# Two feed-forwards of a four-layer float32 network in chunks of 128 inner columns, with per-row gates on three mixed chunks

**Profile.** One profiled execution on the slowest core, in us unless ns is written; L12 is line 12 of the kernel. 1 busy time (PEld: TensorE's weight loads), 2 busy tenths in 40 slices (PEclk: granted clock), 3 DMA queues, 4 the chain that ended last, 5 costly groups with the idle time before them and its releaser, 6 DMA issues. The chain is left out here.

```text
span 2715.3 us, 48100 instructions
## 1 busy us (share of the span) xinstructions
PE 2497.8 (92%) x17004; PEld 2002.9 (74%) x17004; DVE 1741.4 (64%) x3450; ACT 1309.3 (48%) x2700; POOL 478.1 (18%) x638
## 2 busy tenths in 40 slices
PE   6999999999999898999999997999978897999898
PEld 5978889788898776666666665888877686666676
DVE  6666566675666566666666665666665456777676
ACT  3554545545455435556555554333344132777333
POOL 2011010110101013122222210122222023220111
PEclk9999999999999898999999999899989688999899
DMA  2000000000000001011000000111110100100111
GB/s 61 17 4 15 8 15 15 4 15 14 9 0 0 29 22 40 22 26 26 19 19 21 17 17 13 35 46 46 46 31 5 54 0 21 33 20 19 33 32 31
DMA packets 38795, 61.38 MB, mean 23 GB/s; under 512 B 9348, under 2 KB 23092, under 8 KB 37492
## 3 DMA queue, kind: packets, MB, share of 16 engines
q1 hardware_dynamic: 38660, 59.57, 7.8%
HBM read 45.53 MB, written 1.05 MB: 17 GB/s over the span
## 5 line engine op out<-in xcount | busy, mean ns | idle before, releaser
L163 PE MATMUL PS<-XTH,WH 128*128 128x512 f32 (+1 forms) x688 | 277.6, 403 | 19.0 <-DVE QTL L690 11.3
L376 DVE TENSOR_REDUCE negmax<-PS 128x1 f32<-128x1024 f32 x128 | 156.7, 1224 | 205.8 <-PE PS L272 205.8
L163 PE MATMUL PS<-XTL,WH 128*128 128x512 f32 (+1 forms) x688 | 274.8, 399 | 0.0
L163 PE MATMUL PS<-XTH,WL 128*128 128x512 f32 (+1 forms) x688 | 274.0, 398 | 0.0
L356 ACT ACTIVATE PTH<-PS 128x512 fp32r<-128x512 f32 x256 | 139.1, 596 | 248.4 <-PE PS L289 248.4
L1912 DVE COPY PT<-PS 128x512 f32<-128x512 f32 (+3 forms) x176 | 93.9, 533 | 217.6 <-PE PS L1992 216.7
L919 ACT ACTIVATE SIG<-PS 128x512 f32<-128x512 f32 (+1 forms) x140 | 83.5, 597 | 263.3 <-PE PS L163 263.3
L999 DVE SCALAR_TENSOR_TENSOR X<-PS,G,X 128x256 f32<-128x256 f32 x496 | 204.9, 475 | 1.7 <-PE PS L163 1.7
L388 DVE TENSOR_TENSOR PTL<-PS,PTH 128x512 fp32r<-128x512 f32 x256 | 163.8, 682 | 11.9 <-ACT PTH L356 11.9
L163 PE MATMUL PS<-DH,HH 128*128 128x256 f32 (+1 forms) x560 | 159.5, 285 | 6.8 <-DVE HL L986 6.8
L163 PEld LDWEIGHTS PS<-XTH,WH 128*128 128x128 f32 (+1 forms) x688 | 124.3, 181 | 56.2 <-DVE QTL L690 14.7
(11 more groups left out here) (309 smaller groups left out, 7203.2 us busy)
## 6 DMA issues: line engine op xcount, KB each, us to landing
raw<-f_wgu SPq DMA_DIRECT2D x34, 256.0 KB
raw<-a_w SPq DMA_DIRECT2D x8, 1024.0 KB, 5.0
raw<-f_wgu SPq DMA_DIRECT2D x28, 176.0 KB
rawd<-f_wd SPq DMA_DIRECT2D x34, 128.0 KB
rawo<-a_wo SPq DMA_DIRECT2D x16, 256.0 KB, 2.6
CH<-QH SPq DMA_DIRECT2D x32, 128.0 KB, 2.3
CL<-QL SPq DMA_DIRECT2D x32, 128.0 KB, 2.3
raw<-a_w SPq DMA_DIRECT2D x8, 384.0 KB, 3.1
```

What stands on the lines that cost most here:

```text
L163: mm = nc.tensor.matmul(out, a[la], b[rb], start=start and n == 0, stop=stop and n == len(parts) - 1)
L376: nc.vector.tensor_reduce(c.negmax[:, n % RING:n % RING + 1], unit_scores(c, p, n), AX.X, ALU.max, negate=True).then_inc(s.max, 1)
```

**Starting point.**

| what | value |
|---|---|
| time, median of 3 (lowest to highest) | 2713.25 us (2712.65 to 2714.1) |
| the profiled execution: its own time, its span | 2717.09 us, 2715.3 us |
| mean granted clock of TensorE, share of full speed | 0.961 |
| TensorE matmuls busy | 2497.8 us (92%) |
| VectorE busy | 1741.4 us (64%) |
| ScalarE busy | 1309.3 us (48%) |
| GpSimd busy | 478.1 us (18%) |
| layer 0's feed-forward, first to last activation of the gate product | 947.61 to 1009.67 us |
| layer 3's feed-forward, first to last activation of the gate product | 2539.09 to 2702.35 us |

**Computes.**

```python
# layer 0: W = (wq - 128) * scale[:, None]; x [1024, 256], 704 inner columns
gate = silu(qlinear(x, wq_gate, s_gate))
up = qlinear(x, wq_up, s_up)
x = x_in + qlinear(gate * up, wq_down, s_down)

# layer 3
scores = sigmoid(X @ gate_w.T)                       # [T, 8]
_, idx = top_k(scores + router_bias, 2)
w = take_along_axis(scores, idx); w = w / clip(sum(w), 1e-12)
gate_full = zeros((T, 8)).at[arange(T)[:, None], idx].set(w)
h1 = einsum('td,edh->eth', X, W1)                    # h = 176 for each expert
h3 = einsum('td,edh->eth', X, W3)
y = einsum('eth,ehd->etd', silu(h1) * h3, W2)
out = einsum('etd,te->td', y, gate_full)
shared = (silu(X @ sw1.T) * (X @ sw3.T)) @ sw2.T     # 352 inner columns
x = x_in + out + shared
```

**Change tried.** The chunks of layer 0 are 6 of 128 columns (768, the last 64 filled with weights that are zero after dequantisation). Those of layer 3 are 14 of 128: 8 with the first 128 columns of one expert each, 3 with the other 48 columns of all the experts in a row (384), and 3 of the shared expert (352 and 32 of zeros). A mixed chunk has columns of more than one expert, so its gates cannot be applied per token after the down product; VectorE multiplies the up product by a tile GB, one gate per inner column and token. GB is made by TensorE: the gates are transposed (eight transposes at unit 0) and spread over the inner columns by a plain float32 product with a 0/1 matrix (two of 512 columns at units 2, 4 and 6), and ScalarE copies them out. The gates on the residual additions of mixed and shared chunks are 1. Beside that, in all four feed-forwards the activation waits for the gate half alone (a semaphore of its own, `gt`); the feed-forwards of layers 0, 2 and 3 are unrolled in place of looped, that of layer 1 keeps its loop; and the final store is three DMAs, of four, two and two tiles of 128 tokens.

```diff
--- before.py
+++ after.py
@@ -45,10 +45,10 @@
 PAD = 32
-F0_I, F0_C, ZERO_POINT = 88, 8, 128.0
+F0_I, F0_C, F0_H, ZERO_POINT = 128, 6, 704, 128.0
 F1_I, F1_E, F1_S, F1_K = 128, 32, 2, 6
 F2_I, F2_E, F2_K, F2_R, LORA_SCALE = 128, 8, 2, 16, 2.0
-F3_I, F3_E, F3_K, F3_SPLIT, F3_S = 88, 8, 2, 2, 4
+F3_I, F3_E, F3_K, F3_H, F3_M, F3_S = 128, 8, 2, 176, 3, 3
 class Space:
@@ -795,7 +795,8 @@
 FFN_SEMS = ("raw0 raw1 deq wh wl gu sig h hh hl down acc xres "
-            "lg lmax lsub lexp lsum lrec lpr ltop ltops lrep lsel gsum grec gate fold foldw lora small sentinel")
+            "lg lmax lsub lexp lsum lrec lpr ltop ltops lrep lsel gsum grec gate fold foldw lora small sentinel "
+            "gt half gturn gtd gb gbd")
 def ffn(nc, c, A, name, f):
@@ -833,6 +834,10 @@
         TOP = A.take("TOP", [P, NT, 8])
         G = A.take("G", [P, C, NT])
         BIAS = A.take("BIAS", [P, E])
+    if f.mixed:
+        GP, GT = A.take("GP", [P, NT, 2 * PAD]), A.take("GT", [2 * PAD, T])
+        SEL, GB = A.take("SEL", [2 * PAD, f.mixed, P]), A.take("GB", [P, f.mixed, T])
     if folded:
         WE = A.take("WE", [P, C, GU + D])
         LO = A.take("LO", [F2_R, C, 3 * D + P])
@@ -852,10 +857,29 @@
         bufs.SGU, bufs.SD = SGU, SD
     if f.router:
         bufs.RW, bufs.BIAS = RW, BIAS
+    if f.mixed:
+        bufs.SEL = SEL
     if folded:
         bufs.LO, bufs.GL, bufs.WE = LO, GL, WE
     small = f.small(bufs)
     n_small = len(small)
+    def pairs_of_chunks(engine, body):
+        if f.unrolled:
+            for i in range(C // 2 - 1):
+                body(i)
+        else:
+            with engine.Fori(0, C // 2 - 1) as i:
+                body(i)
+    def is_mixed(n):
+        return f.mixed and E <= n // 2 < E + f.mixed
+    def gate_chunk(n):
+        return n // 2 - 1 if f.mixed and n in (2, 4, 6) else None
     with nc.Block(name) as block:
         @block.sync
@@ -872,16 +896,20 @@
                 for b in range(2):
                     load(b, b)
-                with sp.Fori(0, C // 2 - 1) as i:
+                def reload(i):
                     for b in range(2):
                         sp.wait_ge(s.deq if f.quant else s.wl, 2 * (2 * i + b + 1))
                         load(b, 2 * i + 2 + b)
+                pairs_of_chunks(sp, reload)
                 for sem in (s.raw0, s.raw1):
                     sp.wait_ge(sem, 32 * (C // 2))
             if f.out is not None:
-                sp.wait_ge(s.acc, CREDIT + per_unit * (2 * C + 1))
-                sp.dma_start(f.out, c.X[:, :, :]).then_inc(f.stored, 16)
-                sp.wait_ge(f.stored, 16)
+                for t, n, quarters in ((0, 4, 4), (4, 2, 6), (6, 2, 8)):
+                    sp.wait_ge(s.acc, CREDIT + per_unit * (2 * C - 1) + per_unit * quarters // 4)
+                    sp.dma_start(f.out[:, t:t + n, :], c.X[:, t:t + n, :]).then_inc(f.stored, 16)
+                sp.wait_ge(f.stored, 48)
         @block.gpsimd
         def _(pool):
@@ -893,9 +921,12 @@
             for b in range(2):
                 split_low(b, b)
-            with pool.Fori(0, C // 2 - 1) as i:
+            def split_pair(i):
                 for b in range(2):
                     split_low(b, 2 * i + 2 + b)
+            pairs_of_chunks(pool, split_pair)
         @block.scalar
         def _(act):
@@ -915,7 +946,7 @@
             def unit(n, k, e):
-                act.wait_ge(s.gu, n + 1)
+                act.wait_ge(s.gt, n + 1)
                 nc.scalar.activation(SIG[0:I, k % 2, :], c.PS[0:I, k % 2, :], f.act).then_inc(s.sig, 1)
                 act.wait_ge(s.h, CREDIT + n + 1)
                 nc.scalar.activation(HH[0:I, k % 2, :], HF[0:I, k % 2, :], ACT.Copy).then_inc(s.hh, 1)
@@ -930,15 +961,29 @@
                 split_high(b, b, (None, 1))
             unit(0, 0, 0)
+            def gates_out(n):
+                if f.mixed and n == 0:
+                    for h in range(2):
+                        act.wait_ge(s.gturn, h + 1)
+                        nc.scalar.activation(GT[:, h * HALF:(h + 1) * HALF], c.PS[0:2 * PAD, 6 + h, :],
+                                             ACT.Copy).then_inc(s.gtd, 1)
+                j = gate_chunk(n)
+                if j is not None:
+                    for h in range(2):
+                        act.wait_ge(s.gb, 2 * j + h + 1)
+                        nc.scalar.activation(GB[:, j, h * HALF:(h + 1) * HALF], c.PS[:, 6 + h, :], ACT.Copy).then_inc(s.gbd, 1)
             def step(i, more):
                 for k in range(4):
                     if more or k < 3:
                         unit(4 * i + k + 1, k + 1, 2 * i + (k + 1) // 2)
+                    if f.unrolled:
+                        gates_out(4 * i + k)
                     if more and k % 2 == 1:
                         split_high(k // 2, 2 * i + 2 + k // 2, (4 * i + k + 1, i + 2))
-            with act.Fori(0, C // 2 - 1) as i:
-                step(i, True)
+            pairs_of_chunks(act, lambda i: step(i, True))
             step(C // 2 - 1, False)
         def fold_vector(dve):
@@ -976,12 +1021,22 @@
                 fold_vector(dve)
             if f.router:
                 f.router_vector(dve, nc, c, s, RW=RW, RWH=RWH, RWL=RWL, EX=EX, SC=SC, PR=PR, RP=RP, LM=LM, LS=LS, LR=LR, GS=GS,
-                                TOP=TOP, G=G, BIAS=BIAS, E=E, K=K, C=C, n_small=n_small)
+                                TOP=TOP, G=G, GP=GP if f.mixed else None, BIAS=BIAS, E=E, K=K, C=C, n_small=n_small)
             def product(n, k, e):
-                dve.wait_ge(s.sig, n + 1)
-                nc.vector.tensor_tensor(HF[0:I, k % 2, :], c.PS[0:I, 2 + k % 2, :], SIG[0:I, k % 2, :],
-                                        ALU.mult).then_inc(s.h, 1)
+                dve.wait_ge(s.gu, n + 1)
+                if is_mixed(n) if f.unrolled else False:
+                    j = n // 2 - E
+                    dve.wait_ge(s.gbd, 2 * (j + 1))
+                    nc.vector.tensor_tensor(HF[:, k % 2, :], c.PS[:, 2 + k % 2, :], GB[:, j, k % 2 * HALF:(k % 2 + 1) * HALF],
+                                            ALU.mult).then_inc(s.half, 1)
+                    dve.wait_ge(s.half, n - 2 * E + 1)
+                    dve.wait_ge(s.sig, n + 1)
+                    nc.vector.tensor_tensor(HF[:, k % 2, :], HF[:, k % 2, :], SIG[:, k % 2, :], ALU.mult).then_inc(s.h, 1)
+                else:
+                    dve.wait_ge(s.sig, n + 1)
+                    nc.vector.tensor_tensor(HF[0:I, k % 2, :], c.PS[0:I, 2 + k % 2, :], SIG[0:I, k % 2, :],
+                                            ALU.mult).then_inc(s.h, 1)
                 dve.wait_ge(s.hh, n + 1)
                 nc.vector.tensor_tensor(HL[0:I, k % 2, :], HF[0:I, k % 2, :], HH[0:I, k % 2, :].bitcast(F32),
                                         ALU.subtract).then_inc(s.hl, 1)
@@ -1016,8 +1071,7 @@
                         dve.wait_ge(s.wl, 2 * (2 * i + 1 + k // 2))
                         dequant(k // 2, 2 * i + 2 + k // 2, i + 2)
-            with dve.Fori(0, C // 2 - 1) as i:
-                step(i, True)
+            pairs_of_chunks(dve, lambda i: step(i, True))
             step(C // 2 - 1, False)
         @block.tensor
@@ -1058,10 +1112,34 @@
                              WL[b][:, :].rearrange("p (k m i) -> p k m i", k=KT, m=2)[:, :, m, :], c.XTH, c.XTL,
                              [((slice(None), kk, slice(None)), (slice(None), kk, slice(hf * HALF, (hf + 1) * HALF)))
                               for kk in range(KT)])
-                mm.then_inc(s.gu, 1)
+                    mm.then_inc((s.gt, s.gu)[m], 1)
+            def spread_gates(n):
+                if f.mixed and n == 0:
+                    pe.wait_ge(s.gate, f.gate_incs)
+                    for h in range(2):
+                        for t in range(4):
+                            mm = nc.tensor.transpose(c.PS[0:2 * PAD, 6 + h, t * P:(t + 1) * P], GP[:, 4 * h + t, :],
+                                                     c.ident[:, :])
+                        mm.then_inc(s.gturn, 1)
+                j = gate_chunk(n)
+                if j is not None:
+                    pe.wait_ge(s.gtd, 2)
+                    pe.wait_ge(s.acc, CREDIT + per_unit * (n + 1))
+                    for h in range(2):
+                        g = slice(h * PAD, (h + 1) * PAD)
+                        nc.tensor.matmul(c.PS[:, 6 + h, :], SEL[g, j, :], GT[g, h * HALF:(h + 1) * HALF],
+                                         start=True, stop=True).then_inc(s.gb, 1)
             def down(n, k):
                 b, hf = (k // 2) % 2, k % 2
+                if f.unrolled:
+                    spread_gates(n)
+                    if n == 1 and f.mixed:
+                        pe.wait_ge(s.gtd, 2)
+                    if n >= 1 and gate_chunk(n - 1) is not None:
+                        pe.wait_ge(s.gbd, 2 * gate_chunk(n - 1) + 2)
                 pe.wait_ge(s.hl, n + 1)
                 pe.wait_ge(s.acc, CREDIT + per_unit * n)
                 if f.router and k < 2:
```

(59 more changed lines are left out.)

**Forecast.** TensorE was taken as the limit in the first and last feed-forward, with time set by the number of chunks. The terms -16.5 -49.7 +8 -2 -2.5 sum to -62.7 us, predicting 2650.5 us, range 2642 to 2659.

**Outcome.** The edit saved 2.2% of the run time.

| | before | after |
|---|---|---|
| time, median (lowest to highest) | 2712.95 us (2712.0 to 2714.1) | 2652.75 us (2651.72 to 2655.2) |
| ratio of the times, 95% interval | | 0.9777 (0.9765 to 0.9789) |
| the profiled execution: its own time, its span | 2717.09, 2715.3 us | 2653.64, 2651.7 us |
| mean granted clock of TensorE | 0.961 | 0.962 |

The change takes 2.2% off: 60 us (57 to 64 by the interval). Forecast were 62.7 us and 2650.5 us. The two traced executions differ by 63.6 us, since the one of before was some 4 us above its median; what follows splits these 63.6 us.

What follows compares the result with a forecast made beforehand.

Steps and rivals of the forecast that it cites:

- the 0.03 us: First and last feed-forward, TensorE: a chunk filled to 128 columns costs 0.03 us more per unit than one of 88.
- -16.5 us: Layer 0's feed-forward: 16 units become 12, so 4 x 4.21 us go and 12 x 0.03 us come.
- -49.7 us: Layer 3's feed-forward: 40 units become 28, so 12 x 4.21 us go and 28 x 0.03 us come.
- the shorter tail: End of each of four feed-forwards: SiLU starts after the gate half, so its 0.60 us leave the tail, -2 us together.
- +8 us: Layer 3's feed-forward: transposes, spreading products, waits before them and VectorE's added product for the mixed chunks' gates, together.
- 1.5 us of transposes: TensorE in layer 3's feed-forward: eight small transposes of the gates add an estimated 1.5 us.
- 4 us of spreading products: TensorE in layer 3's feed-forward: six 512-column plain f32 products, 0.5 to 0.9 us each, 4 us in all.
- 1.5 us of waits before them: Layer 3's feed-forward: before three spreading products TensorE waits for the previous additions, some 0.5 us each.
- 1 us by VectorE: Six units of mixed chunks: one more 0.70 us product; VectorE falls behind, TensorE waits only after about 2 us lag.
- -2 us for the activation in four feed-forwards: Tail of each feed-forward: SiLU starts after the gate half, taking its 0.60 us out, -2 us in all.
- -2.5 us for the store: Kernel end: the store ran alone for 5.7 us; half now starts before the last adds, -2.5 us.
- The way to slower: Three unrolled stages: instruction fetch starves TensorE some 2.5 us per unit, 140 us, kernel 2790 us; slower given 0.02.

**Why the prediction was right, and which of its steps were not.**

**The main cause is the number of units.** TensorE is busy without a gap in both feed-forwards, and a unit (512 tokens of one chunk) takes 4.21 us with 88 inner columns and 4.19 or 4.24 us with 128, so the 0.03 us that the forecast added for the fuller chunk are within what one kernel shows between two traces. Layer 0 went from 16 to 12 units and layer 3 from 40 to 28. Forecast were -16.5 us and -49.7 us for this. With the new chunks alone (and layer 3 unrolled, as its units differ), everything else as before, the kernel took 51 us less (46 to 55, ratio 0.9813), the costs of the gates already in it; with everything but the new chunks it took 4 us less (1 to 6, ratio 0.9986); the whole change takes 60 us less (57 to 64, ratio 0.9777). With layer 0 cut into 12 chunks of 64, the same inner columns at half the width, 56 of the 60 us were gone: a unit then took 4.51 us. Time goes by what a matmul streams, 512 or 256 columns, and not by how much of the array its chunk fills. The start of one 512-column matmul to that of the next is 0.23 us in the trace at full clock for 88 and for 128 columns alike. The Trainium skill, page "TensorE: Matmul & The Clock Gate", section "Back-to-back issue gap", gives the gap of isolated matmuls by the number of streamed columns, some 216 ns for 512 at full clock, and for a stream of weight loads and matmuls, which this kernel is, about 131 ns. The trace agrees with the first in kind, with 233 ns measured; the 131 ns are not reached here, and the measurement decides.

**Layer 0.** Forecast were -16.5 us and a share of the shorter tail; this feed-forward took 17.3 us less in the traces, 17.6 us with the attention behind it.

**The gates of the mixed chunks: the sum right, its terms not.** Forecast were +8 us: 1.5 us of transposes, 4 us of spreading products, 1.5 us of waits before them, 1 us by VectorE. Leaving all of it out made the kernel 7 us faster (uncertain by about 6) and layer 3's feed-forward 7.4 us shorter in the traces. But the transposes took 0.87 us, and the spreading products 1.06 us for a pair, 3.2 us in all, with only 0.18 us of wait each, 0.5 us for the three; and VectorE's second product held nothing up, the mixed units staying 4.24 us apart with it and without it. In its place came a term that was not in the sum, 2.75 us at the start of the stage. Of this, 1.15 us are a later start of the router products: the matrix that spreads the gates is loaded ahead of the weights, whose loads wait for it, and VectorE clears a tile ahead of the router. The other 1.6 us are TensorE's clock: after a wait of 3.05 us instead of 1.92 it fell to its lower level 1.0 us sooner among the router products, which then start 0.21 us apart and not 0.11 (9.55 us for all of them instead of 8.65), and came back later among the gate products (5.08 us for the first twelve instead of 4.38). The forecast had looked at the steady part of the stage only, and not at what the new small loads do ahead of it. The error on VectorE, as far as the traces tell, came from counting its old distances as occupied; with the activation under way after the gate half, 0.6 us of it no longer lie between TensorE's up product and VectorE's, and these pay for the additional 0.7 us: in a mixed unit VectorE goes round in 4.29 us, where TensorE needs 4.24.

**Early activation, unrolling, divided store.** Forecast were -2 us for the activation in four feed-forwards and -2.5 us for the store; measured were together 4 us (1 to 6) without the new chunks. The end of the last store came 3.5 us behind the last addition instead of 5.8, so -2.3 us; the 0.60 us of the activation left the last unit. In the six traces with the early activation layer 1's feed-forward took 317.6 to 318.7 us and layer 2's 123.3 to 124.7, in the two without it 318.9 and 319.3, and 124.9 and 126.1. In layer 3 the early activation also makes the waits before the spreading products shorter: with the activation late, units with such a product took 5.87 us instead of 5.48, so 1.2 us over the three. The new chunks alone and everything but the chunks make 55 us by the ratios and the whole 60 us, with an uncertainty of about 6 us on the difference. The traces give 55.4 + 8.2 = 63.6 us, exactly the whole difference, but this is partly luck: the traced execution of before was 4 us above its median, and it enters the sum twice.

**Layer 3 in sum.** With the gates at 7.4 us and the store at 2.3, the terms make -49.7 + 7.4 - 0.6 - 2.3 = -45.2 us; the traces differ by 46.7. Of the missing 1.5 us, 1.0 are the last 12 down products, which ran mostly at the lower clock in the one trace of before (2.75 us) and at the full clock in all others (1.71 us). No term foresaw it, and 0.5 us stay open.

**What was missed outside the change.** The attention of layer 3, whose code is the same, took 3.0 us longer in the trace after than in the one before. GpSimd's subtraction of the weights began while VectorE still normalised, and one normalisation took 3.5 us instead of 0.4. It is not the unrolled code and not the chunks: it shows as well in the trace with the new chunks but the feed-forward ahead looped, and in the one with the old chunks and the rest of the change. The trace of before differs in the load of these weights, which landed 5.2 us after its issue; in the seven others this took 4.1 to 4.3 us. So GpSimd began 6.36 us into the stage in the trace of before, when VectorE was at its last normalisation, and 5.60 to 5.85 us into it in the six others that did not make it wait. Why the load was slower there is open. Letting GpSimd wait until VectorE had finished made this attention 5.6 us shorter and the kernel 6 us faster (ratios 0.9758 against 0.9781, the executions of the two not overlapping), where 3 us were expected. 3.1 us are the held-up instruction. The other 2.5 us go with the clock: with the hold TensorE was granted 0.60 and 0.69 of full speed in two stretches of the stage's first 60 us, and without it 1.00 and 0.91. That the hold lowers the clock is not shown, as the trace of before has no hold and was granted only 0.78 and 0.87 there. Whether the executions of the kernel before that were not traced had this collision is open; so the 3.0 us are a difference of two traces, and not a proven cost of the change. The Trainium skill, page "SBUF — State Buffer", section "Who interferes with whom", says that GpSimd and a VectorE operation in one of its two-port modes exclude one another for a whole instruction, whichever starts first. The trace agrees on the hold, which ends with GpSimd's 3.65 us instruction. It does not show that the normalisation runs in such a mode: its 0.41 us for 256 columns are what a VectorE copy of 256 columns out of PSUM takes (0.42 us).

**The way to slower** that was named, unrolled stages starved of instructions, did not come: with the unrolled code and the old chunks the units stay 4.21 us apart, and the kernel took 4 us less than before.

In sum 62.7 us were forecast and 60 us (57 to 64) came. The mechanism and the two large terms were right. The small terms of the gates were off by 0.6 to 2.8 us each, and that these nearly cancelled is luck.

**To carry to other kernels.**

Where TensorE is the limit, count matmuls times streamed columns: leftover ends of several experts are worth packing into full chunks even if their gates then cost extra work, here some 7 us spent on 50 saved. Price what a change adds to the start of a stage (loads that others queue behind, a memset ahead of the first product, a longer wait of TensorE and the clock that it then gets) apart from its steady state. And if a stage that was not touched moves, compare the longest instance of each instruction with its median before looking for a cause in the code.

**What was not expected of the hardware.**

- A chunk of 64 columns is slower per unit (4.51 us) than one of 88 (4.21) or 128 (4.19 to 4.24): where TensorE passes between stationary operands of 128 and of 64 rows, about 0.1 us is added to each of the two or three matmul starts around it. With 88 rows no such gap shows.
- The same 128-column unit took 4.24 us in some stages and traces and 4.19 us in others, at full granted clock (layer 0 after the change 4.19, layer 2 4.24; in a second trace of the same kernel layer 0 4.24 and layer 2 4.19). Nothing in the runs tells why.
- A plain float32 product of 512 columns and 32 rows took 0.53 us, in two instructions, against 0.23 us for one of rounded float32.
- The load of layer 3's attention weights took 5.2 us from issue to landing in one trace and 4.1 to 4.3 in seven, and only in the one with the late landing was VectorE not held up for 3.1 us by GpSimd's instruction, where nothing made GpSimd wait.
